# Local attention of a two-layer block as one stage a layer: a projection chunk and an attention unit in each step

## The chip, the cores and the metric

The kernel runs as one program on all 8 cores of one Trainium2 chip. The cores sit on two dies of four. Each core has five engines with an instruction queue of their own: TensorE (PE; its weight loads are PEld), VectorE (DVE), ScalarE (ACT), GpSimd (POOL) and SyncE (SP), which here issues almost all DMAs. They meet only through semaphores. The metric is device time in microseconds (us) of the slowest core; lower is better. The profile is of one execution, on the slowest of its cores.

## What is computed

The program is a stack of four blocks on x of shape 2 x 1024 x 128. Each block computes `x = x + s * silu(f(layernorm(x)))` with an attention s and a second network f. The change concerns f of the first block, a local transformer of two layers (8 heads of 64, window 64). One of its layers, cut to what matters:

```python
def _layer(x, wqkv, qs, ksc, wo, lg, lb, w1, b1, w2, b2):
    h = shift_token(x)
    q, k, v = split(h @ wqkv)            # to heads: (b, 8, n, 64)
    q, k = l2norm(q) * qs, l2norm(k) * ksc
    q, k = rotary_xpos(q, k)
    o = local_attention(q, k, v)         # a 64-query window sees itself and the 64 keys before
    x = x + o @ wo
    ...                                  # layer norm, gated MLP, added to x
```

`local_attention` is a masked softmax over 128 keys for each window of 64 queries. The second layer needs the first one's output.

## The kernel before, in words

Tokens of both batches lie in one row of 2048 (`TOK`), 1024 a batch. Activations are held transposed, 128 features by tokens, in `xnT` and, token-shifted, in `hT`.

The stage list `STAGES` holds, for each layer l and each batch b, `f0_prep{l}{b}`, `f0_att{l}{b}` and `f0_out{l}{b}`, and then `f0_mlp{l}` for both batches. PE, DVE and ACT pass a barrier after each.

**Projection, `f0_prep`.** Eight chunks a batch. Chunk i (`chunk(i)`) is the queries (even i) or the keys (odd i) of four heads for 512 tokens; the heads' two halves of 32 features are two matmuls into two banks of PSUM. With each chunk go:
- PE: the projection (L1078, banks 0 and 1 or 2 and 3 in turn), the sums of squares of the chunk before (`norms`, L1054, L1056, L1057, banks 4 and 5), and the values of one tile of 128 tokens (`values`, L1064, banks 6 and 7). An f32 matmul of the program stands as two instructions in the profile.
- ACT: the square of both halves (L1578), logarithm and exponential of the norm (L1567, L1569, `inverse_norm`), and the value tile to SBUF (L1582).
- DVE: four products with the rotary tables (L1996), which wait for the square, and the scaled copy to `staged` (L1978, `scale_out`), which waits for GpSimd and for the inverse norm.
- POOL: for keys the sum of the two squares (L2433), then difference and sum of the products (L2436). The products with the sine, `by_sin`, have two buffers, one for a chunk.
- SP: eight copies of `staged` (four buffers) to `BF.Q` or `BF.K` (L693), where a head pair fills 128 partitions, and one or two copies of the value tile to `BF.V_back` (L696, L698), shifted by half a tile.

**Attention, `f0_att`, function `windowed`.** Eight units (u) a batch, a unit being 128 queries of all heads. On PE: `scores` (32 small matmuls L757 and two for the mask L761, ring of banks 0 to 3), `turn` (eight transposes L774 to banks 4 and 5), `weigh` (32 matmuls L789, banks 6 and 7 in turn). On DVE: maximum (L1799), its scaling (L1802), reciprocal and normalization (`even`, L1791, L1794), copy of bank 5 (L1786). On ACT: eight exponentials (L1412), copy of bank 4 (L1396), copy of the weighed values (`take`, L1401). PE does scores of unit u+1, the turn of u-1, the weighing of u-2. Scores of units 0 and 4 wait for the copies of the first and of the second four chunks.

**Output, `f0_out`.** Per batch two blocks of 512 tokens, four matmuls each (L1091), added to `xnT` on DVE (L2008).

The order on each engine is written out by hand; nothing reorders it but semaphore waits.

Of the kernel before, what the change touches and what calls it, by code (L numbers as in the profile page):

```python
# [11 lines left out]
P = 128  # L12
# [210 lines left out]
CHUNKS = 2 * 2 * SB  # L223
# [7 lines left out]

STAGES = ["load", "ln0", "a0_prep", "a0_post"]
for _l in range(DEPTH):
    for _b in range(BATCH):
        STAGES += [f"f0_prep{_l}{_b}", f"f0_att{_l}{_b}", f"f0_out{_l}{_b}"]
    STAGES += [f"f0_mlp{_l}"]
# [6 lines left out]
def build(nc, w, out):  # L243
    with ExitStack() as ctx:
# [233 lines left out]
        def window_events():  # L478
            e = Events("att_", vmm=8, vset=8, scored=QT, maxed=QT, probs=8 * QT, summed=QT, taken=QT)
            e["low"], e["inv"], e["even"] = event("prep_lo", QT), event("post_inv", QT), event("post_norm", QT)  # L480
            e["vback"] = event("att_parts", 16 * (2 * QT - 1))
            e["turned"], e["first"], e["second"] = event("io_turned", QT), event("att_high", QT), event("att_joined", QT)
            return e
# [26 lines left out]
        for l in range(DEPTH):  # L510
            FS.append(Events("fshift_", h=3 * BATCH))
            for b in range(BATCH):
                FP[l, b] = Events("fprep_", proj=2 * CHUNKS, sq=CHUNKS, nrm=CHUNKS, log=CHUNKS, inv=CHUNKS, product=4 * CHUNKS,
                                  sum=2 * CHUNKS, **{f"moved{k}": 16 * 8 * SB for k in range(4)})
                FP[l, b]["out"], FP[l, b]["joined"] = event("prep_raw", CHUNKS), event("prep_rs", CHUNKS // 2)
                FA[l, b] = window_events()
                FO[l, b] = Events("fout_", o=2, y=2)
# [54 lines left out]
        def _(sp):  # L572
# [108 lines left out]
            for l in range(DEPTH):  # L681
                if l:
                    after(sp, before(f"f0_prep{l}0"))
                    fetch(f"f0{l}")
                for b in range(BATCH):
                    e = FP[l, b]
                    for i in range(CHUNKS):
                        x, four, n = chunk(i)
                        sp.wait_ge(*e["out"](i + 1))
                        for h in range(4):  # L690
                            for half in range(2):
                                row = 64 * (h % 2) + 32 * half
                                sp.dma_start((BF.Q, BF.K)[x][row:row + 32, 2 * four + h // 2, blk(n)], staged[32 * h:32 * h + 32, i % 4, half, :]) \  # L693
                                  .then_inc(e[f"moved{i % 4}"].sem, 16)
                        sp.wait_ge(*FA[l, b]["vset"](i + 1))
                        sp.dma_start(BF.V_back[0:HALF, i, :], BF.V[0:HALF, i, :]).then_inc(FA[l, b]["vback"].sem, 16)  # L696
                        if i + 1 < QT:
                            sp.dma_start(BF.V_back[HALF:P, i + 1, :], BF.V[HALF:P, i, :]).then_inc(FA[l, b]["vback"].sem, 16)  # L698
                    if l + 1 < DEPTH and b == BATCH - 1:
                        after(sp, f"f0_prep{l}{b}")  # L700
                        fetch(f"f0{l + 1}_first")
            after(sp, "f0_out11")
# [28 lines left out]
        def _(pe):  # L731
# [9 lines left out]
            def windowed(e, l, b):  # L741

                def scores(u):
                    n = u * P // BL
                    if u * P == n * BL:
                        for k in range(4):
                            pe.wait_ge(*FP[l, b][f"moved{k}"](16 * 8 * (n + 1)))
                    if u >= 2:
                        pe.wait_ge(*e["probs"](8 * (u - 1)))
                    dst = score_ring[u % 2]  # L750
# [16 lines left out]
                def turn(u):  # L767
                    pe.wait_ge(*e["even"](u + 1))
                    if u >= 1:
                        pe.wait_ge(*e["first"](u))  # L770
                        pe.wait_ge(*e["second"](u))
                    for r in range(2):
                        for g in range(4):
                            mm = pe.transpose(bank[4 + r][:, g * P:(g + 1) * P], BF.P[:, u % 4, r, g, :], R["ident"][:, :])  # L774
# [3 lines left out]
                def weigh(u):  # L778
                    pe.wait_ge(*e["first"](u + 1))
                    pe.wait_ge(*e["second"](u + 1))  # L780
                    pe.wait_ge(*e["vback"](16 * (2 * u + 1)))
                    if u >= 2:
                        pe.wait_ge(*e["taken"](u - 1))
# [1795 lines left out]
```

## Time and profile before

| | us |
|---|---|
| median of 3 runs (lowest, highest) | 1314.73 (1311.56, 1323.49) |
| the profiled execution | 1315.65 |
| its span on the slowest core, core 2 | 1313.9 |
| spans of the 8 cores | 1293.7 to 1313.9 |
| mean granted TensorE clock of the 8 cores | 0.838 to 0.853 |
| busy on core 2: PE, DVE, ACT, POOL | 981.2, 757.2, 578.3, 239.4 |

The span runs from the first to the last instruction of a core. Busy time is the sum of an engine's instructions, where matmuls overlap at their ends. The granted clock is the share of TensorE's full speed that the chip let through; 1.0 is its upper level of 2.4 GHz, 0.5 its lower one of 1.2 GHz, and a value between the two means that a stretch has parts at each. A layer's local attention (both batches) is 192 us, and there are two layers.

### The profile page before, as it was taken

What the parts mean: (1) busy time and instruction counts of PE and PEld (TensorE: products, weight loads), DVE (VectorE), ACT (ScalarE), POOL (GpSimd) and SP (SyncE); (2) the same over time, 40 slices, a digit from 0 to 9 for tenths busy, and PEclk for the clock granted to TensorE, in tenths of its full rate; (3) what the DMA queues carried; (4) which work ended last, traced back from release to release, by engine and by line L of the source; (5) the groups of instructions that cost most, each with busy time, mean ns of one, the idle gap of its engine ahead of it and who ended that gap; (6) DMA issues with size and microseconds to landing.
All of it is one profiled execution on the core that took longest, in us unless ns stands there. A gap on an engine that the chain in (4) does not pass through costs nothing.

```text
span 1313.9 us, 23339 instructions; the slowest of 8 cores (1293.7 to 1313.9 us)
## 1 busy us (share of the span) xinstructions
PE 981.2 (75%) x9186; PEld 524.4 (40%) x9198; DVE 757.2 (58%) x1509; ACT 578.3 (44%) x1384; POOL 239.4 (18%) x254
## 2 busy tenths in 40 slices
PE   5577986768767994894896497998875555687986
PEld 2334552355354333633532262322344442462333
DVE  2743312955855485584545466767569963466731
ACT  3323341655564355564544404667430004334675
POOL 2110121901800072081003001224100004000010
PEclk8778778979979998997997677999875567896998
DMA  3587210430440035034040250100000003120000
GB/s 100 129 183 176 74 51 19 106 84 1 113 102 1 0 92 120 5 80 109 2 155 0 55 115 1 26 19 28 8 1 2 2 1 143 38 71 1 17 19 13
DMA packets 45597, 74.37 MB, mean 57 GB/s; under 512 B 13743, under 2 KB 18008, under 8 KB 44720
## 3 DMA queue, kind: packets, MB, share of 16 engines
q1 hardware_dynamic: 43984, 72.65, 21.3%
q8 instruction: 73, 1.20, 0.4%
q10 hardware_dynamic: 1504, 0.23, 0.1%
q14 instruction: 36, 0.29, 0.1%
HBM read 36.06 MB, written 11.72 MB: 36 GB/s over the span
## 4 chain that ended last, share of the span: by engine, by line
PE 46%; DVE 18%; SPq 14%; ACT 8%; issue 6%; DMA 5%; ACTq 2%; POOL 1%; PEld 0%; PEldq 0%; DVEq 0%
SPq L693 10%; PE psum L954 5%; PE psum L917 4%; DVE m_part L1849 3%; PE psum L884 3%; DVE arena L1996 2%; PE psum L1091 2%; DMA arena<-arena 2%; PE psum L774 2%; ACT arena L1494 2%; PE psum L789 2%; PE psum L1107 2%; PE psum L1115 2%; PE psum L1109 2%; PE psum L757 2%
## 5 line engine op out<-in xcount | busy, mean ns | idle before, releaser
L1494 ACT ACTIVATE arena<-psum 128x512 f32<-128x512 f32 (+1 forms) x352 | 185.2, 584 | 141.6 <-PE psum L917 61.2
L1849 DVE TENSOR_REDUCE m_part<-psum 128x2 f32<-128x1024 f32 (+1 forms) x128 | 147.1, 1184 | 48.6 <-PE psum L884 35.3
L2436 POOL TENSOR_TENSOR arena<-arena 128x512 f32<-128x512 f32 x64 | 108.0, 1704 | 257.8 <-DVE arena L1996 257.4
L1412 ACT ACTIVATE arena<-psum,arena 128x128 f32<-128x128 f32 x256 | 91.5, 438 | 27.0 <-DVE arena L1802 27.0
L917 PE MATMUL psum<-arena 128*128 128x256 bf16 (+3 forms) x436 | 92.5, 308 | 13.3 <-issue 6.8
L1996 DVE SCALAR_TENSOR_TENSOR arena<-psum,arena 128x512 f32<-128x512 f32 x128 | 86.9, 744 | 15.8 <-ACT arena L1578 13.1
L757 PE MATMUL psum<-arena 64*64 64x128 f32 x1024 | 47.5, 338 | 54.4 <-DMA arena<-arena 37.8
L954 PE MATMUL psum<-arena 128*32 128x256 f32 (+3 forms) x896 | 76.4, 446 | 9.6 <-POOL arena L2411 4.6
L1799 DVE TENSOR_REDUCE arena<-psum 128x8 f32<-128x1024 f32 x32 | 39.2, 1224 | 64.3 <-PE psum L761 63.7
L722 POOL TENSOR_TENSOR arena<-arena 128x1024 f32<-128x1024 f32 (+1 forms) x13 | 20.7, 1602 | 302.2 <-DMA arena<-dens 302.2
L884 PE MATMUL psum<-arena 24*128 24x512 bf16 (+4 forms) x320 | 59.3, 387 | 19.7 <-DVE m_part L1849 6.0
L1412 ACT ACTIVATION_READ_ACCUMULATOR arena<-psum,arena 128x1 f32 x256 | 68.9, 278 | 0.0
L2411 POOL TENSOR_SCALAR_AFFINE_SELECT arena<-arena 128x128 f32<-128x128 f32 x128 | 36.5, 311 | 175.6 <-ACT arena L1494 175.3
L917 PEld LDWEIGHTS psum<-arena 128*128 128x128 bf16 x448 | 33.1, 99 | 86.8 <-ACT arena L1494 46.6
L1078 PE MATMUL psum<-hT,arena 128*128 128x512 f32 x128 | 62.0, 608 | 6.6 <-DVE hT L1944 5.0
L757 PEld LDWEIGHTS psum<-arena 64*64 64x64 f32 x1024 | 37.7, 170 | 65.3 <-issue 35.4
L1237 PE MATMUL psum<-arena 128*128 128x16 bf16 x1536 | 41.4, 172 | 28.7 <-issue 27.8
L1837 DVE TENSOR_REDUCE m_all<-psum 128x8 f32<-128x1024 f32 x32 | 38.6, 1217 | 37.2 <-PE psum L843 19.6
L1578 ACT ACTIVATE arena<-psum 128x1024 f32<-128x1024 f32 x32 | 32.8, 1024 | 53.4 <-PE psum L1078 53.4
L1237 PEld LDWEIGHTS psum<-arena 128*128 128x128 bf16 x1536 | 40.9, 101 | 32.1 <-issue 32.0
L1978 DVE SCALAR_TENSOR_TENSOR arena<-arena 128x1024 f32<-128x1024 f32 x32 | 49.4, 1545 | 4.6 <-POOL arena L2436 4.6
L774 PE MATMUL psum<-w_ident,arena 128*128 128x128 f32 x256 | 38.8, 302 | 13.5 <-DVE arena L1786 8.9
(284 smaller groups left out, 1884.6 us busy)
## 6 DMA issues: line engine op xcount, KB each, us to landing
arena<-arena SPq DMA_DIRECT2D x256, 64.0 KB, 2.0
arena<-parts SPq DMA_DIRECT2D x48, 192.0 KB, 7.5
arena<-arena SPq DMA_DIRECT2D x60, 128.0 KB, 2.4
arena<-dens SPq DMA_DIRECT2D x10, 512.0 KB
arena<-in_f_w SPq DMA_DIRECT2D x2, 2048.0 KB
parts<-arena SPq DMA_DIRECT2D x5, 576.0 KB, 4.5
arena<-in_f_tab SPq DMA_DIRECT2D x1, 2048.0 KB
parts<-arena SPq DMA_DIRECT2D x10, 192.0 KB, 4.1
```

Source lines behind the costliest of these rows:

```text
L693: sp.dma_start((BF.Q, BF.K)[x][row:row + 32, 2 * four + h // 2, blk(n)], staged[32 * h:32 * h + 32, i % 4, half, :]) \
L757: pe.matmul(dst[HALF * h:HALF * h + HALF, r * BL + g * P:r * BL + (g + 1) * P].rearrange("p (k x) -> p k x", k=2), BF.Q[rows, g, u * P + H ...
L774: mm = pe.transpose(bank[4 + r][:, g * P:(g + 1) * P], BF.P[:, u % 4, r, g, :], R["ident"][:, :])
L884: mm = pe.matmul(dst[:, at:at + x1 - x0], B.Q[a.key_rows(h, False), slot, c, qt * P:(qt + 1) * P], keys_of(h, False, slot, c, slice(x0, x1 ...
L917: mm = pe.matmul(dst[:, at:at + q1 - q0], keys_of(r, True, slot, c, slice(kt * P, (kt + 1) * P)), B.Q[a.key_rows(r, True), slot, c, base + ...
L954: mm = pe.matmul(dst[r, q0:q1], B.V[:, b, g, kt, r], p, start=first and k == 0, stop=last and k == len(segs) - 1, skip_group_check=True)
L1237: mm = pe.matmul(bank[2 * v + q][:, at_s * 2 * KEY_LOW:(at_s + 1) * 2 * KEY_LOW], onea[:, v, t, :, e], onew[:, x, v, t, :, e], start=(x == ...
L1412: act.activation(BF.P[:, u % 4, r, g, :], score_ring[u % 2][:, r * BL + g * P:r * BL + (g + 1) * P], ACT.Exp, bias=BF.low[:, u, r, g:g + 1 ...
L1494: act.activation(B.PT[:, n % 8, 0:cols], bank[a.logit_banks[n % len(a.logit_banks)]][:, 0:cols], ACT.Exp, scale=a.scale) \
L1849: dve.tensor_reduce(row[:, h0:h1 + 1:h1 - h0], score_ring[r % 2].rearrange("p (r x) -> p r x", r=2)[:, :, 0:x1 - x0], AX_X, ALU.max).then_ ...
L1996: dve.scalar_tensor_tensor(out=into, in0=bank[2 * (i % 2) + half], scalar=V[:, 2 * x + half:2 * x + half + 1], in1=table, op0=ALU.mult, op ...
L2436: pool.tensor_tensor(by_cos[:, i % 2, half], by_cos[:, i % 2, half], by_sin[:, i % 2, half], op).then_inc(e["sum"].sem, 1)
```

## The change

The stages `f0_prep`, `f0_att` and `f0_out` of both batches become one stage `f0_att{l}` a layer, without barriers inside. There are 16 chunks and 16 units (n). Six chunks (`LEAD`) go ahead, with banks as before. Then scores 0 and 1 are made, and each further step holds one chunk and one unit, as long as there are chunks; the last units go alone. From chunk 6 on, banks 0 to 3 belong to the scores, 4 and 5 to the turns, and a chunk has only banks 6 and 7: first its two projection halves, and, when square and products have read these, its norms in 6 and its values in 7. The weighing goes to bank 4, which the turn uses as well, and the output projection to bank 5. In a step PE does the norms and values of the chunk of the step before, the weighing of two units back, the output projection in every fourth step, the scores of the next unit, the projection of the step's chunk, and the turn of the unit before. `BF.Q`, `BF.K`, `BF.V` and `BF.V_back` still hold one batch, so the second batch's copies wait for the readers of the first; `staged` has two buffers instead of four, `by_sin` one instead of two. The copies of V are counted with those of Q and K, so the scores wait for them too.

```diff
-CHUNKS = 2 * 2 * SB
+CHUNKS = 2 * 2 * BLOCKS
+LEAD = 6
...
+def chunk_banks(i):
+    return (2 * (i % 2), 2 * (i % 2) + 1, 4 + i % 2, 6 + i % 2) if i < LEAD else (6, 7, 6, 7)
...
-        staged = c.f32(4 * 2 * BL).rearrange("p (s h t) -> p s h t", s=4, h=2)
-        c = Carver(BF.work_at)
-        squares, by_cos, by_sin = (c.f32(2 * 2 * BL).rearrange("p (s h t) -> p s h t", s=2, h=2) for _ in range(3))
-        inverse = c.f32(2 * BL).rearrange("p (s t) -> p s t", s=2)
+        staged, by_cos = (c.f32(2 * 2 * BL).rearrange("p (s h t) -> p s h t", s=2, h=2) for _ in range(2))
+        by_sin = c.f32(2 * BL).rearrange("p (h t) -> p h t", h=2)
+        squares = BF.spent[:, 0:4].rearrange("p (s h) t -> p s h t", s=2)
+        inverse = BF.spent[:, 4:6]
...
+                    if n >= SB:
+                        sp.wait_ge(*e["scored"](4 * (n - 1) + 1))
...
+                    if i >= QT:
+                        sp.wait_ge(*e["summed"](i - QT + 2))
...
+                def proj(i):
...
+                    if i >= LEAD:
+                        pe.wait_ge(*p["log"](i))
+                        pe.wait_ge(*e["vset"](i))
...
+                def norms(i):
...
+                    if i >= LEAD:
+                        pe.wait_ge(*p["product"](4 * (i + 1)))
...
+                def values(i):
+                    if i >= LEAD:
+                        pe.wait_ge(*p["product"](4 * (i + 1)))
+                        pe.wait_ge(*p["sq"](i + 1))
...
+                def turn(n):
+                    pe.wait_ge(*e["even"](n + 1))
+                    pe.wait_ge(*(e["taken"](n) if n else p["log"](LEAD)))
...
+                for i in range(LEAD):
+                    proj(i)
+                    if i >= 1:
+                        norms(i - 1)
+                    values(i)
+                norms(LEAD - 1)
+                proj(LEAD)
                 scores(0)
                 scores(1)
...
+                for u in range(1, TILES + 3):
+                    i = LEAD + u
+                    if i <= CHUNKS:
+                        norms(i - 1)
+                        values(i - 1)
+                    if 2 <= u < TILES + 2:
+                        weigh(u - 2)
+                    if u >= 6 and u % 4 == 2:
+                        out((u - 6) // 4)
+                    if u + 1 < TILES:
                         scores(u + 1)
+                    if i < CHUNKS:
+                        proj(i)
+                    if u <= TILES:
                         turn(u - 1)
...
+                for u in range(1, TILES + 2):
+                    i = LEAD + u
+                    if i <= CHUNKS:
+                        inverse_norm(i - 1)
+                        value_set(i - 1)
+                    if u >= 2:
+                        take(u - 2)
+                    if u < TILES:
+                        exponentials(u)
+                    if i < CHUNKS:
+                        square(i)
+                    if u <= TILES:
+                        moved(u - 1)
...
+                def products(i):
...
+                    if i >= 1:
+                        dve.wait_ge(*p["sum"](2 * i))
...
+                for u in range(1, TILES + 3):
+                    i = LEAD + u
+                    if u <= TILES:
                         even(u - 1)
+                    if u >= 6 and u % 4 == 2:
+                        add_out((u - 6) // 4)
+                    if u + 1 < TILES:
+                        maxima(u + 1)
+                    if i <= CHUNKS:
+                        scale_out(i - 1)
+                    if i < CHUNKS:
+                        products(i)
+                    if u <= TILES:
+                        moved(u - 1)
```

The change moves instructions on PE, DVE, ACT and SP; two places on PE and DVE show how. In these rows `hT,arena 128x512` is a matmul of the projection, `w_blk_half` one of the norms, `arena,hT` the values, `64x128` and `w_identb` the scores, `w_ident` the turn, `64x64` the weighing; in brackets stand the semaphores waited for.

PE before, at the end of the first batch's eight chunks and the start of its attention:

```order
L1078 MATMUL psum<-hT,arena 128x512 [waits fprep_sq,fprep_product]
L1078 MATMUL psum<-hT,arena 128x512
L1056 MATMUL psum<-arena,w_blk_half 128x512 [waits fprep_log,fprep_sq]
L1057 MATMUL psum<-arena,w_blk_half 128x512
L1064 MATMUL psum<-arena,hT 128x512 [waits att_vset]
L1054 MATMUL psum<-arena,w_blk_half 128x512 [waits prep_rs,fprep_log,fprep_sq]
L757 MATMUL psum<-arena 64x128 [waits fprep_moved1,fprep_moved2,fprep_moved0,fprep_moved3,att_vset,stage_done]
L757 MATMUL psum<-arena 64x128 x15
L761 MATMUL psum<-arena,w_identb 128x512 x2
```

A chunk's norms stand right behind the next chunk's projection here, and no scores stand ahead of the last norms. And a unit in the middle of that attention:

```order
L757 MATMUL psum<-arena 64x128 [waits att_probs]
L757 MATMUL psum<-arena 64x128 x15
L761 MATMUL psum<-arena,w_identb 128x512 x2
L774 MATMUL psum<-w_ident,arena 128x128 [waits att_joined,att_high,post_norm]
L774 MATMUL psum<-w_ident,arena 128x128 x7
L789 MATMUL psum<-arena 64x64 [waits att_parts,att_taken,att_joined,att_high]
L789 MATMUL psum<-arena 64x64 x15
```

A unit here is scores, turn and weighing, with nothing between. PE now, one whole step with an even chunk (line numbers are those of the changed kernel):

```order
L782 MATMUL psum<-arena,w_blk_half 128x512 [waits fprep_product,fprep_sq]
L783 MATMUL psum<-arena,w_blk_half 128x512
L792 MATMUL psum<-arena,hT 128x512 [waits fprep_sq,fprep_product]
L842 MATMUL psum<-arena 64x64 [waits att_joined,att_high]
L842 MATMUL psum<-arena 64x64 x15
L812 MATMUL psum<-arena 64x128 [waits att_probs]
L812 MATMUL psum<-arena 64x128 x15
L816 MATMUL psum<-arena,w_identb 128x512 x2
L767 MATMUL psum<-hT,arena 128x512 [waits att_vset,fprep_log]
L767 MATMUL psum<-hT,arena 128x512
L829 MATMUL psum<-w_ident,arena 128x128 [waits att_taken,post_norm]
L829 MATMUL psum<-w_ident,arena 128x128 x7
```

The two loops have become one: between the norms of a chunk and its projection, which stood next to each other, now come weighing, scores and turn of other units, and the norms and the values have got a wait for `fprep_product`, DVE's products.

DVE before, the last products and scaled copies of the batch, then the first maximum of the attention and its scaling:

```order
L1996 SCALAR_TENSOR_TENSOR arena<-psum,arena 128x512 [waits prep_raw,fprep_sq,fprep_proj]
L1996 SCALAR_TENSOR_TENSOR arena<-psum,arena 128x512 x3
L1978 SCALAR_TENSOR_TENSOR arena<-arena 128x1024 [waits fprep_moved2,fprep_inv,fprep_sum]
L1978 SCALAR_TENSOR_TENSOR arena<-arena 128x1024 [waits fprep_moved3,fprep_inv,fprep_sum]
L1799 TENSOR_REDUCE arena<-psum 128x8 [waits att_scored,stage_done]
L1802 TENSOR_SCALAR arena<-arena 128x8 [waits att_maxed]
```

Products and maxima stand in two stages here, parted by the barrier's `stage_done`. DVE now, one step:

```order
L1874 RECIPROCAL arena<-arena 128x8 [waits att_probs]
L1877 TENSOR_TENSOR arena<-arena 128x1024 [waits post_inv]
L1864 TENSOR_REDUCE arena<-psum 128x8 [waits att_scored]
L1867 TENSOR_SCALAR arena<-arena 128x8 [waits att_maxed]
L1857 SCALAR_TENSOR_TENSOR arena<-arena 128x1024 [waits fprep_moved2,fprep_inv,fprep_sum]
L1848 SCALAR_TENSOR_TENSOR arena<-psum,arena 128x512 [waits prep_raw,fprep_sum,fprep_sq,fprep_proj]
L1848 SCALAR_TENSOR_TENSOR arena<-psum,arena 128x512 x3
L1885 COPY arena<-psum 128x512 [waits att_summed,io_turned]
```

The maximum of a unit now stands ahead of a chunk's scaled copy and products, and the copy of the turned scores behind them; the products have a wait for `fprep_sum`, GpSimd's sums of the chunk before.

## Rows read from the trace of the kernel before

**Rows 1.** Windows: us, busy PE PEld DVE ACT POOL, PEclk, DMA share, GB/s

```profile
223.40:262.30 38.90, 31.97 (x76) 13.22 (x76) 34.74 (x42) 22.55 (x32) 31.73 (x20) 0.98 0.38 88
...
311.20:319.20 8.00, 7.14 (x16) 2.94 (x16) 1.38 (x2) 0.00 (x0) 0.00 (x0) 1.00 0.00 1
...
223.38:415.42 192.04, 148.74 (x1360) 86.87 (x1360) 124.95 (x166) 107.24 (x352) 63.50 (x40) 0.89 0.29 70
462.13:654.48 192.35, 148.24 (x1360) 86.23 (x1360) 124.66 (x166) 107.27 (x352) 63.49 (x40) 0.90 0.29 69
```

**Rows 2.** Timeline of PE, projection stage: start, us, line, shape, count [idle before]

```profile
223.38 1.95 PE L1078 MATMUL psum<-hT,arena 128*128 128x512 f32 x4 [2.37 <-DVE hT L1944]
...
245.52 1.02 PE L1064 MATMUL psum<-arena,hT 128*128 128x512 f32 x2
246.38 1.88 PE L1078 MATMUL psum<-hT,arena 128*128 128x512 f32 x4
```

**Rows 3.** Timeline of PE, attention stage, first batch of layer 0

```profile
295.17 1.11 PE L757 MATMUL psum<-arena 64*64 64x128 f32 x32
296.21 0.61 PE L761 MATMUL psum<-arena,w_identb 128*128 128x512 bf16 x2
296.86 1.06 PE L774 MATMUL psum<-w_ident,arena 128*128 128x128 f32 x8
297.86 1.15 PE L789 MATMUL psum<-arena 128*64 128x64 f32 x32
298.94 1.11 PE L757 MATMUL psum<-arena 64*64 64x128 f32 x32
...
304.18 1.06 PE L774 MATMUL psum<-w_ident,arena 128*128 128x128 f32 x8 [1.63 <-DVE arena L1786]
```

**Rows 4.** Timeline of SP's queue, the copies of the first two chunks

```profile
233.11 5.07 SPq L693 DMA_DIRECT2D arena<-arena  x8
...
239.50 5.02 SPq L693 DMA_DIRECT2D arena<-arena  x8
```

**Rows 5.** Timeline of PE, matmuls behind long idle times, both layers

```profile
257.62 1.10 PE L1054 MATMUL psum<-arena,w_blk_half 128*128 128x512 f32 x2 [2.41 <-POOL arena L2433]
...
285.50 1.98 PE L757 MATMUL psum<-arena 64*64 64x128 f32 x32 [7.77 <-DMA arena<-arena]
...
417.23 5.37 PE L1097 MATMUL psum<-hT,mean_of 128*128 128x512 f32 x8 [2.54 <-DVE hT L1944]
...
462.13 3.49 PE L1078 MATMUL psum<-hT,arena 128*128 128x512 f32 x4 [2.60 <-DVE hT L1944]
465.46 1.02 PE L1064 MATMUL psum<-arena,hT 128*128 128x512 f32 x2
...
656.30 5.37 PE L1097 MATMUL psum<-hT,mean_of 128*128 128x512 f32 x8 [2.53 <-DVE hT L1944]
```

**Rows 6.** Timeline of ACT: a square, the first of eight exponentials, a take

```profile
225.43 1.02 ACT L1578 ACTIVATE arena<-psum 128x1024 f32<-128x1024 f32 x1 [3.79 <-PE psum L1078]
...
290.69 0.36 ACT L1412 ACTIVATE arena<-psum,arena 128x128 f32<-128x128 f32 x1
...
293.43 0.65 ACT L1401 ACTIVATE arena<-psum 128x512 f32<-128x512 f32 x1
```

**Rows 7.** Timeline of DVE: products, scaled copies, a maximum

```profile
226.59 5.36 DVE L1996 SCALAR_TENSOR_TENSOR arena<-psum,arena 128x512 f32<-128x512 f32 x8 [1.90 <-ACT arena L1578]
231.87 1.22 DVE L1978 SCALAR_TENSOR_TENSOR arena<-arena 128x1024 f32<-128x1024 f32 x1
...
240.55 1.90 DVE L1978 SCALAR_TENSOR_TENSOR arena<-arena 128x1024 f32<-128x1024 f32 x1
...
296.85 1.22 DVE L1799 TENSOR_REDUCE arena<-psum 128x8 f32<-128x1024 f32 x1
```

**Rows 8.** Timeline of POOL: the sums of the first chunk

```profile
228.08 2.59 POOL L2436 TENSOR_TENSOR arena<-arena 128x512 f32<-128x512 f32 x2 [16.39 <-DVE arena L1996]
```

**Rows 9.** DMA issues of the page: copies of V, KB each, us to landing

```profile
arena<-arena SPq DMA_DIRECT2D x60, 128.0 KB, 2.4
```

More of the change, by code:

```diff
@@ L478, in window_events @@
         def window_events():
[L479 to L482, printed above, removed]
+            n = TILES
+            e = Events("att_", vmm=n, vset=n, scored=n, maxed=n, probs=8 * n, summed=n, taken=n)
+            e["low"], e["inv"], e["even"] = event("prep_lo", n), event("post_inv", n), event("post_norm", n)
+            e["turned"], e["first"], e["second"] = event("io_turned", n), event("att_high", n), event("att_joined", n)
             return e
@@ L682, in _ @@
                 if l:
-                    after(sp, before(f"f0_prep{l}0"))
+                    after(sp, before(f"f0_att{l}"))
                     fetch(f"f0{l}")
[L685 to L701, printed above, removed]
@@ L702, in _ @@
-            after(sp, "f0_out11")
+                p, e = FP[l], FA[l]
+                for i in range(CHUNKS):
+                    x, four, n = chunk(i)
+                    sp.wait_ge(*p["out"](i + 1))
+                    if n >= SB:
+                        sp.wait_ge(*e["scored"](4 * (n - 1) + 1))
+                    for h in range(4):
+                        for half in range(2):
+                            row = 64 * (h % 2) + 32 * half
+                            sp.dma_start((BF.Q, BF.K)[x][row:row + 32, 2 * four + h // 2, blk(n % SB)], staged[32 * h:32 * h + 32, i % 2, half, :]) \
+                              .then_inc(p[f"moved{i % 4}"].sem, 16)
+                    sp.wait_ge(*e["vset"](i + 1))
+                    if i >= QT:
+                        sp.wait_ge(*e["summed"](i - QT + 2))
+                    sp.dma_start(BF.V_back[0:HALF, i % QT, :], BF.V[0:HALF, i % QT, :]).then_inc(p[f"moved{i % 4}"].sem, 16)
+                    if (i + 1) % QT:
+                        sp.dma_start(BF.V_back[HALF:P, i % QT + 1, :], BF.V[HALF:P, i % QT, :]).then_inc(p[f"moved{i % 4}"].sem, 16)
@@ L791, in weigh, with out @@
                     mm.then_inc(e["summed"].sem, 1)
-                pe.wait_ge(*e["vset"](QT))
+                def out(n):
+                    pe.wait_ge(*e["taken"](4 * (n + 1)))
+                    for g in range(4):
+                        mm = pe.matmul(bank[5], R[f"f0_wo{l}"][:, g, :], BF.o[:, g, blk(n % SB)], start=(g == 0), stop=(g == 3))
+                    mm.then_inc(FO[l]["o"].sem, 1)
+                weights_in(pe, f"f0{l}_first" if l else "f00")
+                for i in range(LEAD):
[3 more added lines that the diff above has]
+                    values(i)
@@ L1418, in windowed, with moved @@
-                moved(QT - 1)
-                take(QT - 2)
-                take(QT - 1)
+                            act.activation(BF.P[:, n % 4, r, g, :], score_ring[n % 2][:, r * BL + g * P:r * BL + (g + 1) * P], ACT.Exp,
+                                           bias=BF.low[:, n % QT, r, g:g + 1], scale=8.0, accum_out=BF.sum[:, n % QT, r, g:g + 1]).then_inc(e["probs"].sem, 1)
+                def moved(n):
+                    act.wait_ge(*e["turned"](n + 1))
+                    if n >= 2:
+                        act.wait_ge(*e["summed"](n - 1))
+                    act.activation(BF.T[:, n % 2, 0].rearrange("p g q -> p (g q)"), bank[4], ACT.Copy).then_inc(e["first"].sem, 1)
@@ new lines, in take @@
+                def take(n):
+                    t = n % QT * P
+                    act.wait_ge(*e["summed"](n + 1))
+                    if n >= QT and n % 4 == 0:
+                        act.wait_ge(*FO[l]["o"](n // 4 - 1))
+                    act.activation(BF.o[:, :, t:t + P], bank[4].rearrange("p (g q) -> p g q", g=4), ACT.Copy) \
+                       .then_inc(e["taken"].sem, 1)
+                for i in range(LEAD):
+                    square(i)
+                    if i >= 1:
+                        inverse_norm(i - 1)
+                    value_set(i)
@@ L1983, in _ @@
                 shift(FS[l], xnT)
[L1984 to L2009 removed]
+                windowed(l)
+                barrier(dve, f"f0_att{l}")
                 f = FM[l]
```

342 lines of the change are left out of this document (151 added, 191 removed).

## Prediction

> **What bounds the kernel now.** I read the windows view first, then the timelines of TensorE, SP, ScalarE, VectorE and GpSimd over the first batch of layer 0. One layer's local attention, from its first projection to the end of its last residual add, takes 192.04 us in layer 0 and 192.35 us in layer 1, at a granted clock of 0.89 and 0.90 [rows 1]. It is two batches with one pattern. The projection stage holds TensorE busy 31.97 of 38.90 us at a clock of 0.98 [rows 1]: eight chunks, one after the other, whose matmuls stand back to back [rows 2]. Then the eight units of attention run back to back, about 3.77 us each [rows 3], with one hole: SP issues a chunk's ten copies in 6.39 us [rows 4], eight chunks take it some 51 us, and the scores of the second half wait 7.77 us for the last copy [rows 5]. The output projection of the two blocks takes 7.14 us by itself [rows 1]. So three limits follow one another: TensorE, SP's queue, then the chain of one unit.
>
> **The change part by part, at full clock.** Chunks 0 to 5 run as before. From chunk 6 on every step holds one chunk and one unit, and all products of a chunk (projection, norms, values) go through banks 6 and 7 alone. I therefore look for the chain through these banks, not for the busy sum.
>
> Durations. On TensorE, start to start, a matmul of 512 f32 columns takes 0.43: two of them go from 245.52 to 246.38 [rows 2]. A projection is four of them, 1.72; norms are four for an even chunk and two for an odd one (1.29 on average), values two, 0.86. Scores take 1.04 and some 0.45 for the mask, 1.5; a turn 1.0; a weighing 1.08 [rows 3]. ScalarE's square takes 1.02, eight exponentials 2.74 (290.69 to 293.43), the take behind them 0.65 [rows 6]. VectorE's products take 5.36 for eight, so 2.7 a chunk, the scaled copy 1.22 or 1.90, the maximum 1.22 [rows 7]. Handovers between engines are some 0.1 us: the square starts at 225.43, where the projection ends at 225.33 [rows 2, 6], and the products at 226.59, where the square ends at 226.45.
>
> Step of chunk i (i = 6 to 15). The norms of a chunk now wait for its products, since they overwrite bank 6. The products wait for the square, the square for the projection. And in TensorE's program order between norms of chunk i-1 and those of chunk i stand: norms 1.29, values 0.86, weighing 1.08, scores 1.5, projection 1.72, of which 6.45; the projection's last matmul ends 0.16 late, then 0.1, square 1.02, 0.14, products 2.7, 0.1, together 4.2. One step is 10.7 us. Beside these 4.2 us TensorE has only the turn (1.0), so it idles 3.2 us in every step. VectorE's way from the scores to the products (maximum 1.22, scaled copy 1.22, handovers and a small scaling 0.5: 2.9) ends just before the square's way (projection, handover and square: 3.0), and ScalarE's eight exponentials end about when the projection does; both are covered by a few tenths only, so a scaled copy of 1.90 would add some 0.5 us a step.
>
> Layer at full clock:
> - First projection to first scores. SP starts 233.11 - 223.38 = 9.73 us in [rows 2, 4]; in the changed kernel 1.4 us later, since the single buffer of sine products makes chunk 1's products wait for GpSimd's sums, which end at 230.67 [rows 8] and not 229.3. Four chunks at 6.39 are 25.6, and the last copy lands 2.4 later [rows 9]: 39.1 us. Before it was 38.9 [rows 1].
> - Scores 0 and 1 and the products of chunk 6, up to its norms: 4.2.
> - Nine steps, norms of chunk 6 to norms of chunk 15: 9 x 10.7 = 96.3, and 2 more in the first, where scores 2 wait for the first exponentials: 98.3.
> - Output projection of the first block, now in a step's chain: 3.5. The same for the second, third and fourth, below.
> - Scores 4 and 8 wait for the copies of chunks 7 and 11, which leave one step earlier. From the start of the following chunk's products SP needs 0.1 + 6.39 + 2.4 = 8.9, TensorE gets to the scores in 6.5; chunk 7 has one copy less: 1.8 + 2.4 = 4.2.
> - Rest of the step of norms 15 up to its turn: 0.9 + 0.9 + 1.1 + output 3.5 + scores 1.5 = 7.9. Scores 12 wait for chunk 15: after scores 11 the maximum, the scaled copy, nine copies and the landing take 11.3, TensorE fills 4.9: 6.4.
> - Seven units without a chunk. Turn and weighing share bank 4, and a unit's ring is weighing 1.1, take 0.5, eight exponentials 2.74, copy 0.6, handovers 0.2: 5.2 each, where it was 3.77: 36.4. Two output projections 7.0, last add 0.8.
>
> Sum: 39.1 + 4.2 + 98.3 + 3.5 + 4.2 + 7.9 + 6.4 + 36.4 + 7.0 + 0.8 = 207.8 us a layer against 192.04 and 192.35. What goes (the barriers, the 7.77 us hole, a second lead of 39 us) is less than what comes. Both layers: +31.2. The MLP, all other stages and the weight fetches keep their places; I cost them at nothing.
>
> **The clock.** The trace of before has not this step, but it has idles of its length. After idles of 2.53 to 2.67 us the next matmuls ran at the lower level: five such on this core, the first at 417.23 (eight matmuls in 5.37 us, where 3.6 is full clock), the last at 656.30 [rows 5]. At 462.13 four matmuls took 3.49, not 1.88, and from 465.46 on the clock was full again. After 2.41 us (257.62) it stayed full, after 7.77 us (285.50) it was low. So an idle costs 1.6 to 1.8 us of TensorE's time where it reaches about 2.5 us, and each step's is 3.2 with TensorE on the path on both sides. Bounds: 0 (the clock holds, as after 2.41) and 3.4 (low for twice as long). I take 1.7, the nearest rows. Nine steps are 15.3; the two waits for copies swallow 3.4 of it; scores 0 start cold (+1.6, as they did before): 13.5 a layer, 221.3. (The 192 us of before contain their own low stretches.)
>
> The tail units have 3.6 us of TensorE's work in 5.2, so an idle of 1.6. The turn at 304.18 ran at full clock after 1.63 us in the same kind of unit [rows 3], so I add nothing there. The Trainium skill (TensorE: Matmul & The Clock Gate, section on psum-queue depth-cycling) says that short idles between groups of matmuls, when they come often, are enough to swing the clock. By the page's rule the seven units would run low as well, an estimate of 1.1 us each from the doubled weighing, 8 us a layer; the row speaks against it, and the sum leaves it out.
>
> Total: (221.3 - 192.04) + (221.3 - 192.35) = +58.2. The profiled execution took 1315.65 (span 1313.9), so 1373.9; its time stands 0.9 above the median of 1314.73, so about **1373**.
>
> **The rivals.**
> 1. The clock holds in the steps: only the chain is left, 207.8 a layer, 1314.7 + 31.2 = 1346. For it: TensorE is busy 70% of a step, and 2.41 us did no harm. Against: all five idles just above 2.5 us did.
> 2. Faster: the engines take chunk and unit alongside, and the step costs what its busiest engine works: TensorE 7.45 us. That is 3.2 us less in nine steps and no idle for the clock: 207.8 - 28.8 = 179.0, 2 x -13.2, 1288. It decides from the point where the products of a chunk end before TensorE's turn does. For it: VectorE (products 2.7, scaled copy 1.22, maximum 1.22 and the unit's own work) has no more to do in a step than TensorE. Against: the wait of the norms for the products, in the order below. The Trainium skill (Perfetto Trace Analysis, Optimization Strategy) says that interleaving stretches with different busiest engines may improve performance; by that rule this rival is the outcome, and the same page (Optimizing Tensor Performance, Matmuls) asks that independent groups rotate through different PSUM banks, which the two banks here don't.
> 3. The clock stays low through the whole steps: 6.45 us more in nine of them, 58 a layer, 207.8 + 58 = 266, 1462. Against: full clock right after 465.46 in dense work.
> 4. No change within 1%: the hidden waits and barriers pay for the longer chain. It needs steps of about 9 us at full clock; no row gives that.
>
> **How the numbers follow.** Forecast 0.76, rival 1 0.14, rival 2 0.03, rival 3 0.02, rival 4 0.05. The forecast's own range is 1355 (every third idle costs) to 1396 (half of them low for twice as long, or the scaled copy at 1.90 in every step). The range takes in rival 1: 1337 to 1396. A measurement of this kernel tells about 1% from no change (1301.6 to 1327.9): faster 0.03, same 0.05, slower 0.92.
>
> **What would show it.** In the profile after: a layer of 214 to 230 us; steps of 10.5 to 12.5 us between the norms; TensorE idle 3.0 to 3.3 us before each norms matmul, released by VectorE's products; norms after such idles at twice their 0.43 us; waits for copies at scores 4, 8 and 12; tail units of 5.2 us. Wrong if products start before the square ends, if the idle is under 2.4 us, or if the clock in the steps is above 0.95.

## The result and the profile after

The changed kernel took 1369.63 us (median of four runs), the kernel before, run beside it, 1319.11. One run of each (1452.03 and 1372.74) fell in a slower state of the chip, in which the cores of a die show a lower clock; the ratio leaves these two out, and without them the medians are 1368.7 and 1314.73. The ratio of the times is 1.039, with a 95% interval from 1.0347 to 1.0434: slower, as forecast, and 3 to 4 us below the forecast 1373. The profiled execution took 1368.7 us with a span of 1367.0, core 0 last.

The windows of the changed kernel, same columns as [rows 1]: first projection to scores 0, to the norms of chunk 6, to those of chunk 15, to scores 12, to the end of layer 0's last residual add; then layer 0 and layer 1 whole.

```profile
225.75:264.50 38.75, 28.05 (x58) 10.99 (x59) 24.72 (x32) 17.91 (x25) 22.67 (x15) 0.89 0.36 84
264.50:269.85 5.35, 5.35 (x69) 3.62 (x69) 4.98 (x7) 0.30 (x2) 2.54 (x2) 0.53 0.36 84
269.85:381.43 111.58, 82.39 (x726) 45.99 (x724) 70.41 (x93) 62.07 (x213) 27.94 (x23) 0.89 0.29 67
381.43:402.28 20.85, 11.88 (x119) 6.76 (x119) 7.48 (x10) 9.30 (x38) 1.24 (x1) 0.76 0.30 69
402.28:445.62 43.34, 32.09 (x392) 22.17 (x392) 17.52 (x26) 18.03 (x76) 0.00 (x0) 0.84 0.04 16
225.75:445.62 219.87, 159.75 (x1360) 89.53 (x1360) 125.11 (x166) 107.61 (x352) 54.40 (x40) 0.86 0.26 61
492.13:711.59 219.46, 157.99 (x1360) 88.25 (x1360) 124.77 (x166) 107.56 (x352) 54.42 (x40) 0.88 0.25 60
```

The layers grew by 27.8 and 27.1 us over the 192.04 and 192.35 of [rows 1]; their sum, 54.9, is all of the change (the span of the slowest core grew by 53.1). Five counts of instructions are the same as before (1360 matmuls, 166, 352, 40): the same work, placed differently. In the third window TensorE is busy for 82 of 112 us and VectorE for 70: no engine is full, so the steps are a chain.

TensorE's timeline in the steps (columns as in [rows 2]): four norms, each behind a turn, of which the first is shown; then the scores that wait for copies, and the tail.

```profile
276.12 1.04 PE L829 MATMUL psum<-w_ident,arena 128*128 128x128 f32 x8
280.81 2.05 PE L780 MATMUL psum<-arena,w_blk_half 128*128 128x512 f32 x2 [3.65 <-DVE arena L1848]
...
293.88 2.05 PE L782 MATMUL psum<-arena,w_blk_half 128*128 128x512 f32 x2 [3.15 <-DVE arena L1848]
...
318.50 1.10 PE L782 MATMUL psum<-arena,w_blk_half 128*128 128x512 f32 x2 [3.15 <-DVE arena L1848]
...
329.67 1.10 PE L780 MATMUL psum<-arena,w_blk_half 128*128 128x512 f32 x2 [3.10 <-DVE arena L1848]
...
350.86 1.11 PE L812 MATMUL psum<-arena 64*64 64x128 f32 x32 [0.36 <-DMA arena<-arena]
...
402.28 1.98 PE L812 MATMUL psum<-arena 64*64 64x128 f32 x32 [6.46 <-DMA arena<-arena]
...
412.57 1.15 PE L842 MATMUL psum<-arena 128*64 128x64 f32 x32 [1.52 <-ACT arena L1462]
...
417.70 1.15 PE L842 MATMUL psum<-arena 128*64 128x64 f32 x32 [1.52 <-ACT arena L1462]
...
433.35 1.92 PE L829 MATMUL psum<-w_ident,arena 128*128 128x128 f32 x8 [0.79 <-ACT arena L1470]
436.15 1.98 PE L842 MATMUL psum<-arena 128*64 128x64 f32 x32 [0.88 <-DVE arena L1885]
...
438.82 6.07 PE L850 MATMUL psum<-arena 128*128 128x512 f32 x8 [0.69 <-ACT arena L1470]
```

L1848 is the products. Each norms waits 3.1 to 3.7 us for them behind the turn, nine times a layer. A pair of matmuls that takes 1.10 at full clock takes 2.05 at the low one. In layer 0 the clock fell after seven of these nine idles (after the one that ends at 329.67 a microsecond later, in the values, which took 1.53 instead of 1.02), not after those that end at 318.50 and 370.25; in layer 1 it fell after four of nine. The tail units are 5.13 us apart (412.57, 417.70). The last turn, weighing and output projection ran low again, though no idle there was longer than 2.12 us.

The link between projection and norms, on ScalarE and VectorE, in the step that ends with the norms at 293.88:

```profile
289.89 1.02 ACT L1429 ACTIVATE arena<-psum 128x1024 f32<-128x1024 f32 x1
```

```profile
289.55 1.23 DVE L1857 SCALAR_TENSOR_TENSOR arena<-arena 128x1024 f32<-128x1024 f32 x1
291.00 2.73 DVE L1848 SCALAR_TENSOR_TENSOR arena<-psum,arena 128x512 f32<-128x512 f32 x4 [0.22 <-ACT arena L1429]
```

The square ends at 290.91, the products start 0.09 later and end at 293.73, 0.15 ahead of the norms. The scaled copy ended 0.22 before: covered, but only just.

### The profile page after: what moved, and what is told of

Read it like the earlier page. It is cut to its first block, busy times and chain, and to the rows that moved or that the text cites. A ratio compares the mean times of both kernels' runs of the same rounds, so it can differ in the third digit from the quotient of the medians.

```text
span 1367.0 us, 23410 instructions; the slowest of 8 cores (1350.1 to 1367.0 us)
## 1 busy us (share of the span) xinstructions
PE 996.1 (73%) x9198; PEld 524.8 (38%) x9198; DVE 757.9 (55%) x1509; ACT 579.0 (42%) x1384; POOL 221.8 (16%) x254
## 4 chain that ended last, share of the span: by engine, by line
PE 46%; DVE 18%; ACT 13%; DMA 7%; issue 6%; SPq 5%; POOL 2%; ACTq 1%; PEld 0%; PEldq 0%; DVEq 0%
PE psum L1027 5%; ACT arena L1454 4%; PE psum L990 4%; DVE arena L1848 4%; SPq L700 4%; DMA arena<-dens 3%; DMA arena<-arena 3%; PE psum L842 3%; PE psum L957 3%; DVE m_part L1953 3%; PE psum L850 3%; ACT arena L1567 2%; PE psum L792 2%; PE psum L1137 2%; PE psum L1145 2%
## 5 line engine op out<-in xcount | busy, mean ns | idle before, releaser
L2507 POOL TENSOR_TENSOR arena<-arena 128x512 f32<-128x512 f32 x64 | 86.8, 1356 | 243.3 <-DVE arena L1848 241.8
L990 PE MATMUL psum<-arena 128*128 128x256 bf16 (+2 forms) x448 | 96.2, 311 | 17.4 <-ACT arena L1567 6.2
L1848 DVE SCALAR_TENSOR_TENSOR arena<-psum,arena 128x512 f32<-128x512 f32 x128 | 87.2, 744 | 22.4 <-ACT arena L1429 11.1
L767 PE MATMUL psum<-hT,arena 128*128 128x512 f32 x128 | 66.1, 642 | 7.1 <-DVE hT L2048 5.0
L1436 ACT ACTIVATE arena<-psum,tiny 128x512 f32<-128x512 f32 x32 | 22.1, 690 | 95.9 <-PE psum L780 52.5
L812 PE MATMUL psum<-arena 64*64 64x128 f32 x1024 | 40.8, 303 | 23.9 <-DMA arena<-arena 20.2
L1454 ACT ACTIVATION_READ_ACCUMULATOR arena<-psum,arena 128x1 f32 x256 | 57.5, 225 | 0.0
L842 PE MATMUL psum<-arena 128*64 128x64 f32 x1024 | 41.7, 241 | 21.5 <-DVE arena L1885 11.2
L842 PEld LDWEIGHTS psum<-arena 128*64 128x64 f32 x1024 | 37.3, 154 | 44.6 <-issue 25.0
L780 PE MATMUL psum<-arena,w_blk_half 128*128 128x512 f32 x32 | 23.2, 812 | 42.8 <-DVE arena L1848 32.1
```

The costliest lines, as they stand in the source:

```text
L767: pe.matmul(bank[b], R[f"f0_qk{l}"][:, 2 * x + half, four * P:(four + 1) * P], hT[:, blk(n)], start=True, stop=True).then_inc(p["proj"].se ...
L842: mm = pe.matmul(bank[4][rows, g * P + HALF * h:g * P + HALF * h + HALF], V[:, u, g * P + HALF * r:g * P + HALF * r + HALF], BF.T[:, n % 2 ...
L990: mm = pe.matmul(dst[:, at:at + q1 - q0], keys_of(r, True, slot, c, slice(kt * P, (kt + 1) * P)), B.Q[a.key_rows(r, True), slot, c, base + ...
L1454: act.activation(BF.P[:, n % 4, r, g, :], score_ring[n % 2][:, r * BL + g * P:r * BL + (g + 1) * P], ACT.Exp, bias=BF.low[:, n % QT, r, g: ...
L1848: dve.scalar_tensor_tensor(out=into, in0=bank[b], scalar=V[:, 2 * x + half:2 * x + half + 1], in1=table, op0=ALU.mult, op1=ALU.mult).then_ ...
L2507: pool.tensor_tensor(by_cos[:, i % 2, half], by_cos[:, i % 2, half], by_sin[:, half], op).then_inc(e["sum"].sem, 1)
```

## The experiments

Seven kernels ran; each is the changed kernel with an edit, of which the diff shows the main lines, and ratios are to the kernel before, run beside it.

**Order within a step.** TensorE's part; ScalarE's square and VectorE's products move in the same way.

```diff
+                    if i < CHUNKS:
+                        proj(i)
                     if u + 1 < TILES:
                         scores(u + 1)
-                    if i < CHUNKS:
-                        proj(i)
                     if u <= TILES:
                         turn(u - 1)
```

> Same banks and waits as the changed kernel; only the order within a chunk step is another: TensorE issues the projection ahead of the scores, ScalarE the square ahead of the exponentials, VectorE scaled copy and products ahead of the maximum. My theory (a step is the chain norms, values, weighing, projection, square, products, because norms and the next projection share banks 6 and 7): the scores (1.5 us) leave the chain and fill the gap, so a step falls from some 10.4 to some 9, the idle before the norms from 3.1 to some 1.6 us, and with it the low clock goes: a layer of some 193 to 198 us, kernel about 1320 (1312 to 1332). Rival (a step is set by the work of SP's queue or of VectorE, and TensorE's idle is only what is left over): the idle moves to another place, steps stay at 10.4 to 12, 1360 to 1372.

1322.45 us, ratio 1.0057 (1.0039 to 1.0074); layers of 197.0 and 198.7. The window from the norms of chunk 6 to those of 15, then a step on TensorE:

```profile
272.51:363.12 90.61, 75.29 (x725) 41.71 (x724) 64.86 (x91) 62.16 (x213) 27.98 (x23) 0.98 0.37 86
```

```profile
296.73 1.96 PE L767 MATMUL psum<-hT,arena 128*128 128x512 f32 x4
298.62 1.11 PE L812 MATMUL psum<-arena 64*64 64x128 f32 x32
...
300.11 1.03 PE L829 MATMUL psum<-w_ident,arena 128*128 128x128 f32 x8
302.67 1.10 PE L780 MATMUL psum<-arena,w_blk_half 128*128 128x512 f32 x2 [1.52 <-DVE arena L1848]
...
311.76 1.10 PE L782 MATMUL psum<-arena,w_blk_half 128*128 128x512 f32 x2 [1.57 <-DVE arena L1848]
```

The scores now fill half of the gap, steps are 9.1 and 9.9 us in turn, and the clock over the steps is 0.98 where it was 0.89. No wait and no bank differs: the order in which a step is written cost 47 us, the clock's part included. SP's and VectorE's work, which the rival named, is the same.

**The clock alone.** Two matmuls more in each gap, the chain as it was.

```diff
                     if u <= TILES:
                         turn(u - 1)
+                    if i < CHUNKS:
+                        pe.wait_ge(*e["probs"](8 * (u + 1)))
+                        for half in range(2):
+                            pe.matmul(score_ring[u % 2][:, half * BL:(half + 1) * BL], R["ident"][:, :], hT[:, blk(0)], start=True, stop=True)
```

> Order, waits and the rest as in the changed kernel; in each of the nine steps with a projection TensorE does two more f32 matmuls of 512 columns behind the turn (their result is overwritten by the next scores), in the time in which it idled: 1.7 us of the 3.1. The chain is untouched. My theory (idles of 3.1 us drop the clock, and a low clock stretches the chain): steps at 10.4 us, each with an idle of some 1.4 us and the clock full, a layer 10 to 13 us shorter, 1343 to 1350. Rival (the low clock is not bound to the idle, or is off the path): low clock in the steps as before, 1366 to 1373, or later by what the added matmuls cost. Its other half: the gain over both layers is a measure of the term of 13.5 us a layer in the sum.

1356.34 us, ratio 1.0298 (1.0268 to 1.0327): 13 us less, between the two expectations. The window from the norms of chunk 6 to those of 15, and a step in it (L882 are the added matmuls):

```profile
271.05:373.61 102.56, 87.66 (x761) 47.32 (x760) 70.42 (x93) 61.66 (x213) 27.95 (x23) 1.00 0.30 73
```

```profile
300.00 1.04 PE L829 MATMUL psum<-w_ident,arena 128*128 128x128 f32 x8
300.87 1.88 PE L882 MATMUL psum<-hT,w_ident 128*128 128x512 f32 x4
304.14 1.10 PE L780 MATMUL psum<-arena,w_blk_half 128*128 128x512 f32 x2 [1.38 <-DVE arena L1852]
```

More work for TensorE made the kernel faster: the clock went from 0.89 to 1.00 and the nine steps from 111.58 to 102.56 us. So the low clock hung on the idles. What it gave back is 9.0 us in these steps and some 2 behind the last norms in layer 0 (the stretch up to scores 12 fell from 20.85 to 18.54). The whole layers fell less, to 210.6 and 212.7: lead and tail, with no edit in them, took 0.9 and 1.2 more in layer 0 on the core profiled here. The prediction's clock term was 13.5 us a layer, 27 for both; filling the gap gave back 13 by the times of the kernels and 16 by the layers.

**Banks, in the old order.** Norms to bank 4, values to bank 5. The values now wait for VectorE's copy of the turned unit, so that copy goes ahead of the products; what this move is worth by itself wasn't measured. In short:

```diff
-    return (...) if i < LEAD else (6, 7, 6, 7)
+    return (...) if i < LEAD else (6, 7, 4, 5)
...
-                    if i >= LEAD:
-                        pe.wait_ge(*p["product"](4 * (i + 1)))
+                    if i > LEAD:
+                        pe.wait_ge(*e["first"](i - LEAD))
```

> From chunk 6 on norms go to bank 4 and values to bank 5, which they share with the unit, and only the projection stays in banks 6 and 7. Norms then wait for ScalarE's copy of the turned unit and not for the products, the next projection for the products. VectorE copies the turned unit ahead of the products; every other order as in the changed kernel. My theory (the wait for products is there because norms overwrite the projection's bank): the idle before even norms falls from 3.1 to some 0.8 us, steps to some 8.5 to 9.3, clock full, a layer of some 200 us, 1331 (1318 to 1342). Rival (the step's length is VectorE's or SP's work): steps stay above 10, the idle comes back at the projection or at the weighing, 1355 to 1372.

1340.57 us, ratio 1.0186 (1.0152 to 1.0219); layers of 203.6 and 205.2, at the upper end of the expectation.

```profile
307.34 1.10 PE L786 MATMUL psum<-arena,w_blk_half 128*128 128x512 f32 x2 [0.82 <-ACT arena L1475]
...
317.17 1.10 PE L784 MATMUL psum<-arena,w_blk_half 128*128 128x512 f32 x2 [1.68 <-POOL arena L2517]
...
336.83 1.99 PE L817 MATMUL psum<-arena 64*64 64x128 f32 x32 [3.90 <-DMA arena<-arena]
```

The norms' wait for the products is gone. What is late next is ScalarE's copy of the turned unit (0.82) and, for odd chunks, GpSimd's sum of the squares (1.68). So the shared banks caused the wait, and 29 us hung on it. Steps without an output projection or a wait for copies take 8.1 and 9.8 us in turn, 9.0 on average, as expected. What the expectation lacked is the last row: in the shorter steps the copies come late, and scores 4 and 8 wait 2.77 and 3.90 us in layer 0, where the changed kernel had 0 and 0.36, and start at the low clock (0.95 over the steps).

**The tail alone.** Weighings of the last seven units in banks 6 and 7, which are free there.

```diff
-                                mm = pe.matmul(bank[4][rows, ...
+                                mm = pe.matmul(bank[weigh_bank(n)][rows, ...
...
-                    pe.wait_ge(*(e["taken"](n) if n else p["log"](LEAD)))
+                    if n > RING:
+                        pe.wait_ge(*e["first"](n))
+                        pe.wait_ge(*e["second"](n))
+                    else:
+                        pe.wait_ge(*(e["taken"](n) if n else p["log"](LEAD)))
```

> The chunk steps are those of the changed kernel. In the seven units without a chunk the weighings take banks 6 and 7 in turn (free by then), the turn no longer waits for the take of the unit before, scores go ahead of the weighing on TensorE and the exponentials ahead of the take on ScalarE. My theory (turn and weighing share bank 4, so weighing, take, exponentials and copy follow one another: 5.1 us a unit): a unit falls to some 3.8 us, seven of them give some 6 to 9 us a layer back, 1353 to 1358. Rival (the tail is bound by the exponentials or by the low clock): less than 2 us a layer, 1366 to 1372.

1348.4 us, ratio 1.0258 (1.0226 to 1.0289); layers of 210.6 and 209.4, more than expected.

```profile
408.36 1.15 PE L856 MATMUL psum<-arena 128*64 128x64 f32 x32
409.44 1.09 PE L838 MATMUL psum<-w_ident,arena 128*128 128x128 f32 x8
410.46 1.11 PE L817 MATMUL psum<-arena 64*64 64x128 f32 x32
...
412.04 1.15 PE L856 MATMUL psum<-arena 128*64 128x64 f32 x32
...
430.64 3.70 PE L865 MATMUL psum<-arena 128*128 128x512 f32 x8 [0.69 <-ACT arena L1495]
```

A unit takes 3.68 us instead of 5.13. What the expectation lacked is the last row: the final output projection runs at full clock (3.70, not 6.07).

**All three.** The step is now written so on TensorE, and ScalarE and VectorE follow it:

```diff
+                    if u >= 2:
+                        weigh(u - 2)
+                    if i < CHUNKS:
+                        proj(i)
+                    if u >= 6 and u % 4 == 2:
+                        out((u - 6) // 4)
+                    turn(u - 1)
+                    scores(u + 1)
```

> The edits of the three runs before this one together: norms in bank 4 and values in bank 5 from chunk 6 on, the order within a chunk step (projection, turn, scores on TensorE; square ahead of the copy of the turned unit and of the exponentials; scaled copy, copy, products, maximum on VectorE), and the ring of two banks in the seven units without a chunk. Measured apart, against the changed kernel at 1369.6 they gave 47 us (order), 29 (banks) and 21 (tail). My theory (each removes another link of one chain, and with all gone TensorE's own work of some 7.5 us sets the step): steps of 8 us, tail units of 3.7, a layer of 168 to 178 us, kernel 1268 to 1290, faster than the kernel before. Rival (order and banks remove the same wait, and the next limit, SP's copies of 6.4 us a chunk and their landing or VectorE's work, is near): steps stay at 9 us, only the tail adds to the run with the order, 1298 to 1305.

1270.91 us, ratio 0.9646 (0.963 to 0.9662): 3.5% faster than the kernel before, and 99 us faster than the changed kernel, about the sum of the three apart (47 + 29 + 21 = 97; by the layers of the profiles 44 + 31 + 19 = 93, and all at once 103). The windows from the norms of chunk 6 to those of 15 and of the two layers, then a step:

```profile
272.16:348.72 76.56, 72.87 (x726) 41.45 (x724) 63.42 (x89) 59.42 (x202) 26.79 (x21) 1.00 0.40 96
228.26:394.81 166.55, 142.96 (x1360) 80.21 (x1360) 121.03 (x166) 106.46 (x352) 54.54 (x40) 0.97 0.33 80
439.82:609.53 169.71, 145.14 (x1360) 81.75 (x1360) 119.54 (x166) 106.47 (x352) 54.54 (x40) 0.95 0.32 78
```

```profile
266.54 1.99 PE L822 MATMUL psum<-arena 64*64 64x128 f32 x32 [4.72 <-DMA arena<-arena]
...
287.08 1.02 PE L791 MATMUL psum<-arena,w_blk_half 128*128 128x512 f32 x2
...
295.47 1.10 PE L789 MATMUL psum<-arena,w_blk_half 128*128 128x512 f32 x2
...
297.98 1.15 PE L866 MATMUL psum<-arena 128*64 128x64 f32 x32 [0.55 <-ACT arena L1470]
```

TensorE is busy for 72.87 of 76.56 us at full clock, and no norms waits. Steps are 7.9 and 8.4 us. This is the state that rival 2 of the prediction described; the changed kernel was two banks and an order away from it. The ring of the last units, some 20 us here, was no part of that rival's sum.

**All three but the banks.** As the run before, with norms and values back in banks 6 and 7 and their old waits.

> The last run with one thing undone: norms and values go back to banks 6 and 7, which they share with the projection, as in the changed kernel; the order of the step and the ring of the last units stay. It tells what the shared banks cost once the order is repaired. My theory (with the scores and the turn between projection and norms, the products still end later than TensorE does): the norms wait again for the products, 1.5 us or more a step, steps of 9.3 to 10 instead of 8.2, a layer 10 to 25 us above the last run, 1291 to 1320. Rival (order alone was the cause, the banks are of no account then): within 8 us of the last run, 1271 to 1279.

1339.61 us, ratio 1.0118 (1.0031 to 1.0205), slower than either expectation; layers of 200.1 and 201.8.

```profile
286.01 1.10 PE L787 MATMUL psum<-arena,w_blk_half 128*128 128x512 f32 x2 [1.93 <-DVE arena L1875]
...
291.19 1.96 PE L772 MATMUL psum<-hT,arena 128*128 128x512 f32 x4 [1.27 <-ACT arena L1468]
...
297.48 1.16 PE L785 MATMUL psum<-arena,w_blk_half 128*128 128x512 f32 x2 [1.88 <-DVE arena L1875]
298.44 1.91 PE L797 MATMUL psum<-arena,hT 128*128 128x512 f32 x2
```

The norms wait for the products again, and now the projection waits too: this order puts ScalarE's take ahead of its copy of the values, and with shared banks the projection needs that copy gone. So the banks are worth 69 us in this order by the medians, and 62 by the ratios to the kernel before (1.0118 and 0.9646), but the run doesn't give their price by itself: an order made for separate banks is a bad one for shared ones.

**The first scores.** The fastest kernel with SP's copies of V behind the fourth chunk of each block.

```diff
-                    sp.wait_ge(*e["vset"](i + 1))
+                    for k in (range(i - 3, i + 1) if i % 4 == 3 else ()):
+                        sp.wait_ge(*e["vset"](k + 1))
```

> The fastest run so far with the copies of V (two of a chunk's ten) issued by SP behind the fourth chunk of each block instead of behind each chunk, on semaphores of their own that the weighings wait for. My theory (scores 0 wait only for SP's queue, as in the sum's first term: four chunks of ten copies and the landing): eight copies of 0.63 us leave the queue ahead of scores 0, whose idle of 4.72 us falls to about nothing, so a layer is 3 to 6 us shorter, 1258 to 1266. Rival (the first scores are bound by the chunk's own chain, not by the queue): 1268 to 1273.

1269.76 us, ratio 0.9607 (0.9533 to 0.968), not to be told from the run of all three. In layer 0 the profile shows why; TensorE, then VectorE:

```profile
258.20 1.11 PE L825 MATMUL psum<-arena 64*64 64x128 f32 x32
...
268.36 1.94 PE L849 MATMUL psum<-w_ident,arena 128*128 128x128 f32 x8 [2.63 <-ACT arena L1484]
```

```profile
259.43 2.73 DVE L1891 SCALAR_TENSOR_TENSOR arena<-psum,arena 128x512 f32<-128x512 f32 x4 [0.37 <-ACT arena L1468]
262.07 1.21 DVE L1907 TENSOR_REDUCE arena<-psum 128x8 f32<-128x1024 f32 x1
```

Scores 0 start 35.0 us after the first projection instead of 38.3, without idle. But VectorE does the products of chunk 6 before the first maximum, ScalarE's exponentials start late, and the first turn waits 2.63 us at the end of that line. Layer 0 takes 165.97 against 166.55: SP's queue did hold the first scores, and most of what was gained there was given back one step later. Layer 1 took 165.06; whether that is the edit or the core can't be said from one profile.

## Why the prediction was right, and where its terms were off

By the prediction's terms, layer 0, forecast and measured (221.3 and 219.87 in all):

- First projection to scores 0: 39.1, measured 38.75. Four chunks of SP's copies and the landing, as read from [rows 4, 9].
- Scores 0 and 1 up to the norms of chunk 6, cold: 4.2 + 1.6, measured 5.35 at a clock of 0.53.
- Norms 6 to norms 15: 98.3 for the chain, 3.5 for the output, 4.2 for the waits, 13.6 for eight idles, less 3.4 swallowed: 116.2, measured 111.58. The chain was right: at full clock, with the two matmuls in the gap, this stretch took 102.56, of which 3.6 are the output and 1.7 waits at the scores, so 97.2 against 98.3. The idle of 3.1 was forecast as 3.2, and VectorE's products ended it. The term that was mis-sized is the clock's, 1.7 us for every idle: 13.6 forecast, some 10 measured (111.58 less 97.2, the output and 0.36 of waits). Two of layer 0's nine idles cost nothing (the steps from 318.50 and from 370.25 took 11.2 us, as the same steps did with the gap filled); the others cost 1.5 to 2.7. In layer 1, where only four of nine idles cost anything, the stretch took 109.05, against 103.51 with the gap filled, and the clock's part is some 4 us; the granted clock of these steps is 0.95 there (0.89 in layer 0), at the limit above which the prediction called itself wrong.
- Norms 15 to scores 12: 1.7 + 7.9 + 4.9 + 6.4 = 20.9, measured 20.85, the wait 6.46.
- Scores 12 to the end: 36.4 - 4.9 + 7.0 + 0.8 = 39.3, measured 43.34. Here the step "I add nothing there" failed. At full clock the stretch was even 2 us shorter than forecast, but scores 12 started cold, at the lower clock (some 1.8), and the last turn, weighing and output projection ran low (0.9 + 0.8 + 2.4).

So 221.3 came out near 219.9 because steps that were 4.6 too long stood beside an end that was 4.0 too short; layer 1 came out at 219.46 in the same way, its steps 7.2 below the forecast, its lead 1.9 and its end 4.3 above. The chain was forecast; that the total is this close is luck. The waits for copies at scores 4 and 8 were nothing and 0.36 in layer 0, where the low clock had swallowed them as forecast, and 1.18 and 2.58 in layer 1 (4.2 forecast; the profile names the exponentials there, which had ended 9 us before). Of the range, the upper end of 1396 is reached only with both of its cases at once, which add some 15 and 9 us to 1373; either alone gives 1388 or 1382.

The rule weighed in the tail (the Trainium skill, TensorE: Matmul & The Clock Gate, section on psum-queue depth-cycling: in a kernel measured there, short idles between groups came often enough to swing the clock) was put aside on the strength of one row. The profile after bears out a part of it: four units with idles of 0.9 to 1.5 us held the clock, the last ones with idles of 0.8 to 2.1 didn't, and the cost was 4.1 us, not the estimated 8 and not nothing.

Rival 1 (the clock holds, 1346) is refuted by the profile itself; the run with the filled gap, at 1356, still has the low clock of lead and end. Rival 2 (1288) failed for the reason given against it, the norms' wait for the products: with that wait and the order changed it came true, at 1271 with the ring of the last units, which it didn't count. Rivals 3 and 4 have nothing for them: the clock came back within each step, and no step was near 9 us.

## What to carry to other kernels

When two stages are merged into one loop, write down one round's chain through every shared buffer, in each engine's program order, before adding up busy times: here all engines had room, and two shared banks and a late projection turned 7.5 us of work into a step of 10.4 to 13. Put the producer of the longest chain first in the step and the work that nobody waits for behind it, and give each product of a chunk a bank whose reader is done early. Choose order and banks together: the order made for separate banks was slow with shared ones. An idle of a few microseconds in each round can have a second price, the clock: here two unused matmuls in the gap showed how large it was.

## What the runs showed of the hardware

No single idle time decided the clock. In the changed kernel idles of 3.10 to 3.65 us were followed by the low level in seven of nine steps of layer 0 and in four of nine of layer 1, and by the full one in the others (318.50). Idles of 1.5 us in every step of 9 to 10 us left it full (0.98), but two of 1.9 and 1.3 us in a step of about 11 dropped it in some steps (298.44). The prediction had taken a boundary near 2.5 us from [rows 5]; these runs don't bear it out as a rule. Nor does the kernel before: after 2.17 us a turn ran low in the first attention of the second batch, where 1.06 is full clock, though matmuls behind 2.41 us stayed full (257.62 in [rows 5]).

```profile
365.69 1.52 PE L757 MATMUL psum<-arena 64*64 64x128 f32 x32 [2.17 <-ACT arena L1412]
...
367.97 1.86 PE L774 MATMUL psum<-w_ident,arena 128*128 128x128 f32 x8
```
